# A four-layer fused kernel: convolution output laid out per quarter of the rows and turned by VectorE in 32x32 blocks, with another order of work in layer 2 and on the way into layer 3

**Profile.** The page is one execution under the profiler, slowest core; times in us unless marked ns, Lnnn a source line. Parts: engine busy times, 40 slices in busy tenths (PEclk is TensorE's granted clock), DMA queues, the critical chain, the costliest instruction groups (busy, mean ns, idle before and its releaser), DMA issues.

```text
span 462.0 us, 7705 instructions
## 1 busy us (share of the span) xinstructions
PE 449.5 (97%) x3042; PEld 339.8 (74%) x3042; DVE 206.6 (45%) x478; ACT 112.3 (24%) x228; POOL 74.6 (16%) x63
## 2 busy tenths in 40 slices
PE   7899999999999999999999999999999999799997
PEld 4666878868787787878778777686686773577875
DVE  1441244117116222473634745554364476655732
ACT  2353310111121015113241232111111103541230
POOL 0026420240060033010100101000000103532340
PEclk9779999999999999999999999999999999799999
DMA  8993140013001000002011024078030000012122
GB/s 253 375 335 70 47 137 2 1 47 91 0 0 45 1 0 24 0 3 98 16 47 68 1 78 128 3 249 256 15 92 1 2 0 0 1 47 92 56 82 91
DMA packets 32142, 32.97 MB, mean 71 GB/s; under 512 B 6246, under 2 KB 23014, under 8 KB 31592
## 3 DMA queue, kind: packets, MB, share of 16 engines
q1 hardware_dynamic: 31248, 31.98, 21.7%
q10 hardware_dynamic: 864, 0.57, 0.4%
HBM read 23.63 MB, written 8.91 MB: 70 GB/s over the span
## 4 chain that ended last, share of the span: by engine, by line
PE 90%; DVE 6%; ACT 1%; DMA 1%; issue 1%; DVEq 0%; ACTq 0%
PE bank L981 23%; PE bank L982 21%; PE bank L983 21%; PE bank L992 6%; PE bank L1225 3%; PE bank L1002 3%; PE bank L1216 2%; PE bank L1244 2%; PE bank L1377 1%; DVE gate L784 1%; PE bank L1395 1%; DMA stage<-in_conv 1%; PE bank L1168 1%; PE bank L1254 1%; PE bank L1253 1%; DVE g L780 1%
## 5 line engine op out<-in xcount | busy, mean ns | idle before, releaser
L981 PE MATMUL bank<-wa_hi,y_hi 128*128 128x512 f32 x192 | 78.5, 409 | 0.0
L982 PE MATMUL bank<-wa_lo,y_hi 128*128 128x512 f32 x192 | 75.6, 394 | 0.0
L983 PE MATMUL bank<-wa_hi,y_lo 128*128 128x512 f32 x192 | 75.4, 393 | 0.0
L654 DVE TENSOR_TENSOR x<-bank,x 128x512 f32<-128x512 f32 (+1 forms) x48 | 32.9, 688 | 35.6 <-PE bank L983 35.2
L981 PEld LDWEIGHTS bank<-wa_hi,y_hi 128*128 128x128 f32 x192 | 36.6, 190 | 14.1 <-issue 4.4
L983 PEld LDWEIGHTS bank<-wa_hi,y_lo 128*128 128x128 f32 x192 | 36.5, 190 | 8.1
L982 PEld LDWEIGHTS bank<-wa_lo,y_hi 128*128 128x128 f32 x192 | 36.7, 191 | 7.0
L633 DVE TENSOR_TENSOR F<-bank,ctx_b 128x512 f32<-128x512 f32 x32 | 19.9, 684 | 42.7 <-PE bank L992 42.7
L554 POOL TENSOR_TENSOR st_lo<-F,st_hi 128x512 fp32r<-128x512 f32 x16 | 20.6, 1290 | 105.5 <-ACT st_hi L387 105.5
L365 ACT ACTIVATE y_hi<-bank 128x512 fp32r<-128x512 f32 x32 | 16.8, 602 | 72.7 <-PE bank L1002 72.7
L473 ACT ACTIVATE F<-bank,bias_t 128x512 f32<-128x512 f32 x32 | 19.4, 688 | 43.1 <-PE bank L1216 39.0
(11 more groups left out here) (181 smaller groups left out, 726.5 us busy)
## 6 DMA issues: line engine op xcount, KB each, us to landing
xf<-in_x SPq DMA_DIRECT2D x16, 256.0 KB, 4.6
x<-in_x SPq DMA_DIRECT2D x4, 1024.0 KB, 17.3
scratch_x<-x SPq DMA_DIRECT2D x16, 256.0 KB, 2.0
xf<-scratch_x SPq DMA_DIRECT2D x16, 256.0 KB, 3.7
out_x<-x SPq DMA_DIRECT2D x16, 256.0 KB, 2.0
x<-in_worg SPq DMA_DIRECT2D x1, 1024.0 KB, 9.0
raw_dn<-in_lora_dn SPq DMA_DIRECT2D x1, 1024.0 KB, 11.9
raw_up<-in_lora_up SPq DMA_DIRECT2D x1, 1024.0 KB, 14.0
```

The source lines that it names most:

```text
L654: tt(xt, pb[4 + t][:, :], xt, ALU.add).then_inc(s["x_new"], 1)
L981: mm(out, lh, rh, start=first, stop=False, skip_group_check=True)
L982: mm(out, lh, rl, start=False, stop=False, skip_group_check=True)
L983: return mm(out, ll, rh, start=False, stop=last, skip_group_check=True)
```

**Old kernel.**

| what | before |
|---|---|
| time, median of 3 runs | 462.71 us (461.74 to 464.73) |
| the profiled execution | 464.34 us, span 462.0 us |
| TensorE matmul busy | 449.5 us (97% of the span) |
| VectorE busy | 206.6 us (45%) |
| ScalarE busy | 112.3 us (24%) |
| GpSimd busy | 74.6 us (16%) |
| mean granted TensorE clock | 0.981 |
| TensorE busy in 20 to 50 us | 28.5 of 30 us, clock 0.86 |
| TensorE busy in 380 to 400 us | 16.58 of 20 us, clock 0.92 |
| TensorE busy in 400 to 420 us | 20.0 of 20 us, clock 0.91 |

**Reference program.**

```python
def _L0_cond_ref(x, c, weight, c_weight, bias):          # layer 2 has the same form
    out = lax.conv_general_dilated(x, weight, window_strides=(1,), padding=[(4, 4)],
                                   dimension_numbers=('NCH', 'OIH', 'NCH'), feature_group_count=4)
    return out + jnp.einsum('nd,od->no', c, c_weight)[:, :, None] + bias[None, :, None]

def _L2_ffn_ref(x, W, b, A, Bmat, LiMEs):
    H = jnp.einsum('btd,od->bto', x, W) + b
    z = jnp.einsum('btd,dr->btr', x, A)
    anchors = jnp.arange(1, T, 2)
    H_slice = H[:, anchors, :E]
    delta_slice = jnp.einsum('bar,er->bae', z[:, anchors], LiMEs)
    H_scale = jnp.maximum(jnp.max(jnp.abs(H_slice)), EPS)          # one maximum over everything
    d_scale = jnp.maximum(jnp.max(jnp.abs(delta_slice)), EPS)
    probs = jax.nn.softmax(0.5 * (H_slice / H_scale) + 0.5 * (delta_slice / d_scale), axis=-1)
    ...                                                            # top 2, soft mask, weights
    p_mix = jnp.einsum('bte,er->btr', weights_full, LiMEs)
    return H + jnp.einsum('btr,ro->bto', z * p_mix, Bmat) * scaling

def _L3_ffn_ref(x, W, bias, A, Bf, coeffs, scales):
    out = jnp.einsum('bsd,od->bso', x, W) + bias
    xa = jnp.einsum('bsd,erd->ebsr', x, A)
    return out + jnp.einsum('ebsr,eor,e->bso', xa, Bf, coeffs * scales)

x = x + _L0_ffn_ref(_L0_cond_ref(x, ...)); x = x + _L1_ffn_ref(_L1_cond_ref(x, ...))
x = x + _L2_ffn_ref(_L2_cond_ref(x, ...)); x = x + _L3_ffn_ref(_L3_cond_ref(x, ...))
```

**Patch.** The convolution's array tiles now take a quarter q of the 128 positions of all 16 images, not one image each, so that partition blocks of 32 hold positions 32q to 32q+31. VectorE then transposes `F` in 32x32 blocks into a new SBUF tensor `y_all`, and TensorE's `turn` is gone; `y_hi` and `y_lo` are made per phase r (contiguous, from SBUF) instead of per tile t from PSUM, and the waits of `from_y` follow that. The context bias is kept per image (64 columns instead of 16). The two maxima are taken along the slices, group by group, spread over a diagonal and broadcast by one small matmul with ones; GpSimd's all-reduce is gone. Layer 2's products, convs and slices stand in another order; two of the four `merge_w3` and the first `turn_w` and `mix_limes` are put among layer 2's last products; `mix(3, 0)` comes before the remaining `turn_w`; `deltas(1)` comes later in layer 3's first group.

```diff
+        y_all = sb("y_all", [P, R, G * P])
...
-        ctx_w = sb("ctx_w", [P, 2, CG, R * CO])
+        ctx_w = over("ctx_w", [P, 2, CG, R * CO], 2 * 4 * G * P * R, YB_at[0], 4 * 4 * G * P * R)
...
+        def w3_bank(c):
+
+            return (3, 2, 4, 5)[c]
...
-            def conv_y_hi(layer, i, t, at=0):
-                act.wait_ge(s["yt_ps"], upto(layer // 2, i, t))
+            def conv_y_hi(layer, i, r):
+                act.wait_ge(s["y_turned"], upto(layer // 2, i, CG - 1))
                 y_hi = Y[0] if layer == 0 else y_of(layer, i)[0]
-                copy(y_view(y_hi, t), conv_view(pb[at + t][:, :]), ACT.Copy).then_inc(s["y_hi"], 1)
+                copy(y_hi[:, r, :], y_all[:, r, :], ACT.Copy).then_inc(s["y_hi"], 1)
...
             conv_layer(2, 0)
-            for i in range(NG):
-                if i == 0:
-                    slice_copy(0)
-                if i < NG - 1:
-                    conv_layer(2, i + 1)
-                    slice_copy(i + 1)
-
+            slice_copy(0)
+            conv_layer(2, 1)
+            slice_copy(1)
+            conv_layer(2, 2)
+            slice_copy(2)
+
+            act.wait_ge(s["ff_ps"], upto(2, 1, G - 1))
+            conv_layer(2, 3)
+            slice_copy(3)
 
...
             mix_w_sb(0)
             w3_hi(0)
-            mix_w_sb(1)
+            w3_hi(1)
             zp_hi(0)
-            w3_hi(1)
             w3_hi(2)
             w3_hi(3)
+            mix_y(3, 0)
+            mix_w_sb(1)
+            mix_y_hi(3, 0)
+            zp_hi(1)
             mix_w_sb(2)
             mix_w_sb(3)
-            for i in range(NG):
+            for i in range(1, NG):
...
-            nc.gpsimd.partition_all_reduce(amax_all[:, :], amax[:, :], P, bass.bass_isa.ReduceOp.max).then_inc(s["anc_all"], 1)
...
             def conv_y(layer, i, j):
 
                 dve.wait_ge(s["y_ps"], upto(layer, i, j))
-                tt(F[:, j].rearrange("p (t m) -> p t m", t=G), pb[j][:, :].rearrange("p (t m) -> p t m", t=G),
-                   ctx_b[:, layer // 2, j, bass.ds(i * G, G)].unsqueeze(2).broadcast_to((P, G, M)),
+                tt(F[:, j].rearrange("p (n m) -> p n m", n=GB), pb[j][:, :].rearrange("p (n m) -> p n m", n=GB),
+                   ctx_b[:, layer // 2, j, bass.ds(i * GB, GB)].unsqueeze(2).broadcast_to((P, GB, S)),
                    ALU.add).then_inc(s["y_f"], 1)
 
-            def conv_y_lo(layer, i, t, at=0):
-                dve.wait_ge(s["y_hi"], upto(layer, i, t))
+            def conv_turn(layer, i, j):
+
+                dve.wait_ge(s["y_f"], upto(layer, i, j))
+                nc.vector.transpose(y_all.rearrange("p r (n j o) -> p j n r o", n=GB, j=CG)[:, j], F[:, j]).then_inc(s["y_turned"], 1)
+
+            def conv_y_lo(layer, i, r):
+                dve.wait_ge(s["y_hi"], upto(layer, i, r))
                 y_hi, y_lo = Y if layer == 0 else y_of(layer, i)
-                tt(y_view(y_lo, t), conv_view(pb[at + t][:, :]), y_view(y_hi, t).bitcast(F32), ALU.subtract).then_inc(s["y_lo"], 1)
-
-            def sum_rows(t, at=0):
-
-                nc.vector.reduce_sum(ysum[:, :, t * TB:(t + 1) * TB], conv_view(pb[at + t][:, :]), AX.X).then_inc(s["ysum_done"], 1)
+                tt(y_lo[:, r, :], y_all[:, r, :], y_hi[:, r, :].bitcast(F32), ALU.subtract).then_inc(s["y_lo"], 1)
+
+            def sum_rows(r):
+
+                nc.vector.reduce_sum(ysum[:, r, :], y_all[:, r, :].rearrange("p (n o) -> p n o", n=GB), AX.X).then_inc(s["ysum_done"], 1)
...
             with dve.Fori(1, NG) as i:
                 conv0_y_next(i - 1)
+                for j in range(CG):
+                    conv_turn(0, i, j)
                 add_to_x(0, i - 1, 0)
+                conv_y_lo(0, i, 0)
                 add_to_x(0, i - 1, 1)
-                conv_y_split(i, 0)
-                conv_y_split(i, 1)
+                conv_y_lo(0, i, 1)
+                conv_y_lo(0, i, 2)
                 add_to_x(0, i - 1, 2)
-                conv_y_split(i, 2)
+                conv_y_lo(0, i, 3)
                 add_to_x(0, i - 1, 3)
-                conv_y_split(i, 3)
+                for r in range(R):
+                    sum_rows(r)
                 softmax0(i)
...
+            def spread_max():
+
+                dve.wait_ge(s["sl_top"], NG)
+                tt(sl_diag[ZS:SLICES, :].rearrange("p (i e) -> p i e", i=NG),
+                   cst[ZS:SLICES, ZS:SLICES].unsqueeze(1).broadcast_to((2 * E2, NG, 2 * E2)),
+                   sl_top[ZS:SLICES, :].unsqueeze(2).broadcast_to((2 * E2, NG, 2 * E2)), ALU.mult).then_inc(s["sl_diag"], 1)
...
+            def slice_max(i):
+
+                dve.wait_ge(s["sl_sb"], i + 1)
+                nc.vector.tensor_reduce(sl_top[ZS:SLICES, i:i + 1], sl_ring[ZS:SLICES, 0:G * P:2], AX.X, ALU.max,
+                                        apply_absolute_value=True).then_inc(s["sl_top"], 1)
...
-            def conv2_y_lo(i):
-                for t in range(G):
-                    conv_y_lo(2, i, t)
-
-            add_to_x(2, 0, 0)
+            def conv2_turn(i):
+
+                dve.wait_ge(s["y_hi"], upto(2, i - 1, R - 1))
+                for j in range(CG):
+                    conv_turn(2, i, j)
+
             slices(0)
+            slice_max(0)
             anchors(0)
             conv2_y(1)
+            conv2_turn(1)
+            add_to_x(2, 0, 0)
+            conv_y_lo(2, 1, 0)
             add_to_x(2, 0, 1)
-            conv2_y_lo(1)
+            for r in range(1, R):
+                conv_y_lo(2, 1, r)
             add_to_x(2, 0, 2)
             add_to_x(2, 0, 3)
+
             slices(1)
+            slice_max(1)
             anchors(1)
             conv2_y(2)
+            conv2_turn(2)
             add_to_x(2, 1, 0)
+            conv_y_lo(2, 2, 0)
             add_to_x(2, 1, 1)
-            conv2_y_lo(2)
+            for r in range(1, R):
+                conv_y_lo(2, 2, r)
             add_to_x(2, 1, 2)
+            conv2_y(3)
+            conv2_turn(3)
+            add_to_x(2, 1, 3)
+
             slices(2)
+            slice_max(2)
+            conv_y_lo(2, 3, 0)
             anchors(2)
-            conv2_y(3)
-            add_to_x(2, 1, 3)
+            for r in range(1, R):
+                conv_y_lo(2, 3, r)
             add_to_x(2, 2, 0)
-            conv2_y_lo(3)
-            add_to_x(2, 2, 1)
             dve.wait_ge(s["b3_in"], 80)
             dve.wait_ge(s["e3_ready"], 1)
             for c in range(2):
                 ts(b3_scaled[:, c], b3_raw[:, c], e3w[:, c:c + 1], None, ALU.mult).then_inc(s["b3_ready"], 1)
             slices(3)
+            slice_max(3)
+            spread_max()
             anchors(3)
 
-
-            dve.wait_ge(s["anc_sb"], NG)
-            for h in range(2):
-                nc.vector.tensor_reduce(amax[:, h:h + 1], anc[:, :, h * E2:(h + 1) * E2], AX.XY, ALU.max,
-                                        apply_absolute_value=True).then_inc(s["anc_max"], 1)
-            add_to_x(2, 2, 2)
-            add_to_x(2, 2, 3)
-            dve.wait_ge(s["anc_all"], 1)
-
+            dve.wait_ge(s["max_ps"], 1)
+            nc.vector.tensor_reduce(amax_all[:, :], pb[2][:, 0:NG * 2 * E2].rearrange("p (i h e) -> p h i e", i=NG, h=2), AX.XY, ALU.max)\
+                .then_inc(s["max_all"], 1)
...
-            add_to_x(2, 3, 0)
+            add_to_x(2, 2, 1)
...
-            add_to_x(2, 3, 1)
+            add_to_x(2, 2, 2)
...
-            add_to_x(2, 3, 2)
-            add_to_x(2, 3, 3)
+                tt(w3_raw[:, c], pb[w3_bank(c)][:, :], w3_raw[:, c], ALU.add).then_inc(s["w3_f"], 1)
+
+            add_to_x(2, 2, 3)
             w3_sum(0)
             w3_sum(1)
             dve.wait_ge(s["bm_hi"], 1)
             split_b()
+            add_to_x(2, 3, 0)
+            add_to_x(2, 3, 1)
             scale_z(0)
+            zp_lo(0)
+            add_to_x(2, 3, 2)
+            add_to_x(2, 3, 3)
+            for t in range(G):
+                add_delta(0, t)
             w3_sum(2)
-            zp_lo(0)
-            add_delta(0, 0)
             w3_sum(3)
-            for t in range(1, G):
-                add_delta(0, t)
+            mix_y_lo(3, 0)
             scale_z(1)
+            zp_lo(1)
             scale_z(2)
             scale_z(3)
-            zp_lo(1)
-            mix_y_lo(3, 0)
...
-                        for b in range(TB):
-                            last = mm(pb[j][32 * b:32 * b + 32, :].rearrange("p (t m) -> p t m", t=G), w[rows, d, :],
-                                      xf[rows, :, b, d:d + M], start=(d == 0), stop=(d == 2), tile_position=(32 * j, 32 * b),
-                                      skip_group_check=True)
+                        for q in range(M // 32):
+                            last = mm(pb[j][32 * q:32 * q + 32, :].rearrange("p (t b m) -> p t b m", t=G, b=TB), w[rows, d, :],
+                                      xf[rows, :, :, d + 32 * q:d + 32 * q + 32], start=(d == 0), stop=(d == 2),
```

(232 more changed lines are left out.)

23 lines of the change are left out of this document (removed).

**After the run.** The edit saved 3.4% of the run time.

| | before | after |
|---|---|---|
| time, median | 463.72 us (461.74 to 464.96, 4 runs) | 447.35 us (446.87 to 448.68, 4 runs) |
| ratio | | 0.9655, 95% interval 0.961 to 0.970 |
| span of the profiled execution | 462.0 us | 445.1 us |
| TensorE busy | 449.5 us | 430.9 us |
| VectorE busy | 206.6 us | 225.8 us |

The kernel is 16.4 us faster. TensorE's busy time fell by 18.6 us and VectorE's rose by 19.2 us, and the end followed TensorE.

A forecast was written before the change was run, and what follows sets the result against it. The prediction took TensorE, busy 97% of the span, to bound the kernel. Gains of 12.3, 1.5 and 4 us, less 2.5 for waits and 1.5 for things overlooked, gave 13.8 us less: 449 us, range 443 to 457.

The forecast's parts named there:

- Turns removed, seven groups at 1.75 us, 12.3 us: Behind the convolutions: 16 TensorE transposes per group leave the chain, 1.75 us each group, 12.3 us for seven groups.
- VectorE transposes cost as much as an add, 0.68 us, and just fit under the 36 matmuls in layer 0: Layer 0: four transposes, 2.7 us per group; the chain ends after about 6.7 us, covered by 8.3 us of matmuls.
- Into layer 2, 1.5 us of waiting, and up to 1 us for the refill of `xf`: Into layer 2: only 24 matmuls, 5.5 us, cover the chain; 1.5 us waiting, up to 1 us for refilling `xf`.
- The start stays latency-bound and gives 1.5 us: First group: VectorE's transposes replace its turns, which lie between waits; perhaps 1.5 us gained.
- Way from layer 2 into layer 3, 4 us of waits and slow clock: Layer 2 to 3: half the merging leaves, the score chain runs under products; maybe 4 us of waits and slow clock go.
- Slower, near 490 us, if a transpose cost 3 us: VectorE's scattered transposes: at 3 us each TensorE waits about 7 us in seven groups, near 490 us; slower had chance 0.06.
- The sum (13.8 us): Whole kernel: 12.3 + 1.5 + 4 - 2.5 - 1.5 = 13.8 us less.
- the 1.5 us taken off for what I overlooked: Whole kernel: an allowance of 1.5 us subtracted from the gain for anything overlooked.

The follow-up runs named there:

- the convolution part alone: The kernel before with quarter tiles, VectorE's transposes and the split by phase, other orders as before: 452.44 us, and 451.90 us beside the changed kernel.

**Why the prediction was right.**

It said 449 us, 443 to 457; measured 447.35. The main cause is shown: the 16 TensorE transposes that turned each convolution's output left the chain, which was TensorE's. With them put back in the changed kernel, their results unused, it took 458.42 us, 11.1 us more, and in its profile the first `mix` of layer 3 (the small matmuls that open that layer) came 12.2 us later.

- *Turns removed, seven groups at 1.75 us, 12.3 us.* Right. The rest of layer 0, with three of the groups, shrank by 5.24 us = 3 x 1.75. With the turns back they cost 12.2 us up to layer 3, and 1.5 us of that was returned because a stretch at half speed, behind the first `mix` of layer 3, then didn't come.
- *VectorE transposes cost as much as an add, 0.68 us, and just fit under the 36 matmuls in layer 0.* Right: 679 ns each, and behind the start TensorE waits for nothing in layer 0. In the trace of the changed kernel the last split of a group ends at 67.57 us, and the last part of the first product, which reads it, begins 0.9 us later.
- *Into layer 2, 1.5 us of waiting, and up to 1 us for the refill of `xf`, the convolution's input.* Too much: one wait of 0.6 us, and for the refill none in one profile of the changed kernel and 0.2 us in another. Yet with the convolution part alone, all other orders as before, the stretch from layer 2's first convolution to the merging of layer 3's weights shrank by 5.6 us (83.9 to 78.3), not by the 7.0 of four groups, so the new chain cost 1.4 us there.
- *The start stays latency-bound and gives 1.5 us.* This term was mis-sized: it gave 3.1 us in the profiled pair. 2.0 of them are the first convolution, 5.4 us before and 3.4 after; another 0.6 us is its earlier start, whose cause was not looked for. What I hadn't seen in the diff, and what goes with the fast convolution in every profile, is that the 64 small context matmuls ahead of it are 64 columns wide, not 16. Narrowed again, the convolution took 6.0 us in the profile and the bias matmuls came 2.5 us later; yet two of the four executions were as fast as the changed kernel's, and the median moved only from 447.2 to 448.4 us. So how much of the gain in time the width is stays open. The Trainium skill, "TensorE: Matmul & The Clock Gate", section "Part 1: The HAM clock gate", says that the count of slow matmuls at a kernel's start differs from run to run; the spread of 446.5 to 449.4 us fits that, but only one of these starts is in a profile.
- *Way from layer 2 into layer 3, 4 us of waits and slow clock, with half of the merging gone from there.* About right in size: without the new order, on the same chip, the kernel took 451.9 us against 447.2, so it is worth 4.7 us; two pairs of profiles give 2.7 and 4.0. Moving the merging took no TensorE work away, 6.9 us in both kernels; what the profiles show are shorter waits (1.3 us on this way against 3.2) and the 16 turns of the first `mix` at 2.0 us against 3.7. Which of the parts of the new order (merging under products, maxima without GpSimd, other places of the convolutions) gives how much was not tried apart.
- *Slower, near 490 us, if a transpose cost 3 us.* The condition didn't hold, and the figure is too low by its own terms: seven waits of 7 us on 449 us make 498. But the mechanism is real: with every transpose done twice, 19.8 us more VectorE work, the kernel took 461.9 us, though VectorE was busy only 53% of the span.
- The sum (13.8 us) fell 2.6 us short of the measured 16.4. The start was 1.6 us too low, the waits (2.5 us against 1.4) 1.1 us too high, and the 1.5 us taken off for what I overlooked had no counterpart; these make 4.2 us, so other terms, such as the 2.7 to 4.7 us of the new order, came out somewhat lower than counted, or the profiles, single executions, differ that much from the medians.

**What to carry to other kernels.**

In this kernel, with TensorE busy 97% of the span, work moved from it to an engine that is half idle paid nearly in full, because the new chain fits under the matmuls that stand between its input and its first reader. So count those matmuls group by group, and don't go by the other engine's average. Here 2.4 us of transposes per group fitted in layer 0 with about 1 us to spare, and with twice as many 14.6 of the 16.4 us were lost again. When a diff widens small matmuls ahead of a big piece of TensorE work, look in the profile at how fast that piece runs before and after.

**What the runs showed of the hardware.**

- VectorE's 32x32 block transpose of 128x512 4-byte elements, SBUF to SBUF with the output scattered in runs of 8 elements, took 679 ns, the same as an add from PSUM at 684 ns. The Trainium skill, "VectorE: DVE Perf Modes", section "The three transpose paths", puts VectorE's block transpose of 128x128 bf16 at 311 ns, ahead of TensorE's at 390 ns. In this case's float32 streams the order is the other way: 16 TensorE transposes of 128x128 took 1.75 us (0.11 us each), against 679 ns for four tiles' worth on VectorE (0.17 us each). VectorE's are cheaper here because they run beside the matmuls, which TensorE's can't.
- TensorE's speed near the start differed between executions of one kernel: in one profile of the kernel with the convolution part alone, the products behind the bias matmuls (37.8 to 43 us) ran at 0.43 us a matmul, at a granted clock of 0.64 to 0.68 from 35 to 45 us; in another they ran at 0.23 us and 1.00. That stage was 2.7 us longer in the first.
- The granted clock doesn't tell everything: before the change the first convolution took 5.4 us with a granted clock of 1.00 in its rows (10 to 14 us), after it 3.4 us at the same 1.00. With the context matmuls narrowed again it took 6.0 us, and there the granted clock was 0.59 (10 to 16 us), half speed up to 14 us.
- In the profiles, ScalarE's copy and VectorE's subtraction of 128x512 float32 took no less time from SBUF than from PSUM: 619 against 602 ns, and 686 against 685 ns.
